# Cross-attention of a decoder layer: queries and keys projected apart, scores with context tokens on partitions

## The diff under test

The second stage takes over the order of the first, in steps of one pair of heads. The product of the query and key weights is dropped; Wq and Wk are split in a high and a low part, and queries (512 columns) and keys (308 columns) of a pair are projected in each step. Scores come out with the context tokens on partitions, as two row tiles of 64 rows in plain fp32, so that the exponentials serve as weights of the value product without a transpose. The values carry a column of ones, whose product is the sum of the exponentials; VectorE divides the result by it, and the result (instead of the probabilities) is transposed. Values of a group are projected in three blocks of 103, 103 and 102 rows instead of four of 77, copied to `v_rows`, and moved from there to their place by DMA. The DMAs' 12 pieces a group are issued from the SP queue.

```diff
-        m_hi, m_lo = sb("m_hi", [D, NH, D], F32R), sb("m_lo", [D, NH, D], F32R)
+        wq2_hi, wq2_lo = sb("wq2_hi", [D, INNER], F32R), sb("wq2_lo", [D, INNER], F32R)
+        wk2_hi, wk2_lo = sb("wk2_hi", [D, INNER], F32R), sb("wk2_lo", [D, INNER], F32R)
...
-        T_JOBS = ((0, 0, 4), (0, 1, 5), (1, 0, 2), (1, 1, 3), (2, 0, 4), (3, 0, 5), (2, 1, 4), (3, 1, 5))
+        T_JOBS = ((0, 0, 4), (0, 1, 5), (1, 0, 2), (1, 1, 3))
...
-                    def m_product(n):
...
+                    def move(half, j, n):
+                        sp.wait_ge(misc2, n)
+                        for r, b, c, k in v_segments(j):
+                            sp.dma_start(v2[c:c + k, b, half * NP:(half + 1) * NP, 0:HD],
+                                         v_rows[r:r + k, half, j, :].rearrange("r (h d) -> r h d", d=HD))\
+                              .then_inc(v_in[half], 16)
...
-                    def divide(u, q):
-                        rows = e[:, q % 2].rearrange("s b (h c) -> s (b h) c", c=C)
-                        pool.wait_ge(inverted, u + 1)
-                        pool.tensor_tensor(rows, rows, rsum[:].broadcast_to([128, GB * QH, C]), ALU.mult)\
-                            .then_inc(p_ready, 1)
...
+                    def v_step(half, j, i):
+                        if i is not None:
+                            pe.wait_ge(misc2, i)
+                        s, c = slice(v_cut[j], v_cut[j + 1]), slice(half * HALF, (half + 1) * HALF)
+                        three(PS[0:v_cut[j + 1] - v_cut[j], V_BANKS[j] if i is None else B_MISC, :], ctn_hi[:, s],
+                              ctn_lo[:, s], wv2_hi[:, c], wv2_lo[:, c]).then_inc(v_mm, 1)
+
+                    def q_step(p, i, hi, lo, begin=False):
+                        if not begin:
+                            pe.wait_ge(k_ev, i)
+                        c = slice(p * 128, (p + 1) * 128)
+                        three(PS[:, B_QK, :], wq2_hi[:, c], wq2_lo[:, c], hi[:], lo[:]).then_inc(q_proj, 1)
+
+                    def k_step(p, i, hi, lo):
+                        pe.wait_ge(q_ev, i + 1)
+                        c = slice(p * 128, (p + 1) * 128)
+                        three(PS[:, B_QK, 0:GC], wk2_hi[:, c], wk2_lo[:, c], hi[:], lo[:]).then_inc(k_proj, 1)
+
+                    def scores(p, i, begin=False):
+                        pe.wait_ge(q_ev, i + 1)
+                        pe.wait_ge(k_ev, i + 1)
+                        if begin:
+                            pe.wait_ge(misc2, N_PRO)
+                        else:
+                            pe.wait_ge(s_ev, 2 * i)
+                        for b in range(GB):
+                            for h in range(2):
+                                r = slice(h * HD, (h + 1) * HD)
+                                mm = pe.matmul(PS[0:C, B_A + h, b * S:(b + 1) * S], k_sb[r, p % 2, b * C:(b + 1) * C],
+                                               q_sb[r, p % 2, b * S:(b + 1) * S], start=True, stop=True)
+                        mm.then_inc(s_mm, 1)
+
+                    def values(p, i, begin):
+                        if not begin:
+                            pe.wait_ge(norm_done, i)
+                        pe.wait_ge(clipped, i + 1)
+                        for h in range(2):
+                            for b in range(GB):
+                                for r in S_HALVES:
+                                    mm = pe.matmul(PS[r, B_O + h, b * (HD + 1):(b + 1) * (HD + 1)],
+                                                   e[:, p % 2, h, b * S + r.start:b * S + r.stop], v2[:, b, 2 * p + h, :],
+                                                   start=True, stop=True)
+                        mm.then_inc(av_done, 1)
+
+                    def ot_transposes(p, i, begin=False):
+                        pe.wait_ge(norm_done, i + 1)
...
+                    def fin_transposes(i, n):
+                        pe.wait_ge(acc_evac, n)
+                        pe.wait_ge(misc2, i)
+                        four_transposes(B_MISC, lambda b: acc_sb[:, b * S:(b + 1) * S], fin_done)
...
                     def group(g, first, last):
...
+                            if two:
+                                q_step((p + 2) % NP, u + 2, *lat)
+                            if not (first and p < 3):
+                                if p == 3 and not first:
+                                    pe.wait_ge(acc_evac, g)
+                                wo_step((p - 3) % NP, u - 3)
+                            if p < NV:
+                                v_step(1, p, at(f"v1{p}"))
+                            elif 4 <= p < 4 + NV and not last:
+                                if p == 4:
+                                    pe.wait_ge(ctn_ready, g + 2)
+                                v_step(0, p - 4, at(f"v0{p - 4}"))
+                            if not (first and p < 2):
+                                ot_transposes((p - 2) % NP, u - 2, first and p == 2)
+                            if two:
+                                k_step((p + 2) % NP, u + 2, *ct)
+                            if p == 3 and not last:
                                 ct_transposes(g + 2, at("ct"))
+                            if p == 3 and not first:
+                                fin_transposes(at("fin"), g)
+                            if p == 4 and not last:
+                                lt_transposes(g + 2, at("lt"))
+                            if p == 6 and not first:
                                 ft_transposes(g, at("ft"))
+                            if p == 7 and not first:
+                                ffn(at("ff"))
+                            if one:
+                                scores((p + 1) % NP, u + 1)
+                            if p in (0, 4):
+                                pe.wait_ge(v_in[p // 4], V_MOVES * (g + 1))
+                            values(p, u, first and p == 0)
...
+                            exp_step(p, u, first and p < 2)
+                            if two:
+                                q_copy((p + 2) % NP, u + 2)
+                            if p < NV:
...
+                                v_ev(1, p, n + p + 1, B_MISC)
...
+                            if not (first and p < 2):
+                                ot_hi_step(u - 2, first and p == 2)
+                            if two:
+                                k_copy((p + 2) % NP, u + 2)
...
+                            if p == 2 and not first:
+                                acc_to_sbuf(g)
+                            if p == 3 and not last:
                                 cy_step(g + 2)
+                                ct_hi_step(use(g, first, last, "ct"))
...
+                    def clip(p, i):
+                        dve.wait_ge(s_ev, 2 * i + 2)
+                        rows = e[:, p % 2].rearrange("c h s -> c (h s)")
+                        dve.tensor_scalar(rows, rows, EXP_HI, EXP_LO, ALU.min, ALU.max).then_inc(clipped, 1)
...
+                        dve.reciprocal(rden[:], o[:, :, :, HD:HD + 1]).then_inc(rden_done, 1)
+                        dve.wait_ge(rden_done, i + 1)
...
+                        dve.tensor_tensor(on[:, p % 2].rearrange("s b h d -> s h b d"), o[:, :, :, 0:HD],
+                                          rden[:].broadcast_to([128, 2, GB, HD]), ALU.mult).then_inc(norm_done, 1)
```

More of the change, by code:

```diff
@@ L620, in group @@
                                 ffn_copy()
-                            if first and p in (5, 6):
-                                high_split(act, split_b[p - 5:p - 4])
+                            if first and 3 <= p < 7:
+                                high_split(act, split_b[p - 3:p - 2])
                     act.wait_ge(zeroed, 3)
@@ L832, in bsem, with v_segments @@
                 return pb.enter_context(nc.semaphore(name))
+            NV = 3
+            v_cut = [-(-GC * j // NV) for j in range(NV + 1)]
+            VR = max(v_cut[j + 1] - v_cut[j] for j in range(NV))
+            def v_segments(j):
+                t, found = v_cut[j], []
+                while t < v_cut[j + 1]:
+                    n = min(v_cut[j + 1], (t // C + 1) * C) - t
+                    found.append((t - v_cut[j], t // C, t % C, n))
+                    t += n
+                return found
+            V_MOVES = 16 * sum(len(v_segments(j)) for j in range(NV))
             cy = bsb("b_cy", [D, GC])
@@ L838, in decoder_layer @@
             lat_hi, lat_lo = bsb("b_lat_hi", [D, W], F32R), bsb("b_lat_lo", [D, W], F32R)
[L839 to L846, removed]
@@ L867, in decoder_layer @@
+            v_mm = bsem("b_v_mm")
+            v_in = [bsem(f"v_in{half}") for half in range(2)]
+            ones2 = bsem("ones2")
             misc2 = bsem("misc2")
-            acc2_ev, fin2_mm = bsem("acc2_ev"), bsem("fin2_mm")
             ct_mm, cthi_done, ctn_ready, ct_cur = bsem("ct_mm"), bsem("cthi_done"), bsem("ctn_ready"), bsem("ct_cur")
-            lt_mm = bsem("lt_mm")
```

(211 more changed lines are left out.)

398 lines of the change are left out of this document (114 added, 284 removed).

## What the kernel has to compute

```python
x = x + linear_attention(layernorm(x))                    # first stage
# second stage, from here:
lat = layernorm(layernorm(x)) * ln_l_w + ln_l_b           # 64 x 128 x 128
ctx = layernorm(ctx_1024) * ln_c_w + ln_c_b               # 64 x  77 x 128
q = (lat @ Wq).reshape(b, n, 16, 64)
k, v = split(ctx @ Wkv)                                   # each 64 x 77 x 16 x 64
attn = clip(einsum('bhnd,bhsd->bhns', q, k) / 8, -11, 11)
out = einsum('bhns,bhsd->bhnd', softmax(attn), v)
x = x + out.reshape(b, n, 1024) @ Wo + bo
x = x + layernorm(x) @ sign(weight).T
```

## The kernel as it stood

| what | value |
|---|---|
| time, median of 3 | 1483.35 us (1483.33 to 1484.01) |
| the profiled execution: time, span | 1483.56 us, 1481.8 us |
| TensorE matmul, busy | 1446.6 us (98% of the span) |
| TensorE weight load, busy | 1219.8 us (82%) |
| VectorE, busy | 1042.0 us (70%) |
| ScalarE, busy | 1056.3 us (71%) |
| GpSimd, busy | 442.1 us (30%) |
| granted clock, mean | 0.991 |

### Profiler output for the unedited kernel

The page is one execution under the profiler, slowest core; times in us unless marked ns, Lnnn a source line. Parts: engine busy times, 40 slices in busy tenths (PEclk is TensorE's granted clock), DMA queues, the critical chain, the costliest instruction groups (busy, mean ns, idle before and its releaser), DMA issues. The chain is left out here.

```text
span 1481.8 us, 38330 instructions
## 1 busy us (share of the span) xinstructions
PE 1446.6 (98%) x14177; PEld 1219.8 (82%) x14177; DVE 1042.0 (70%) x2450; ACT 1056.3 (71%) x2130; POOL 442.1 (30%) x331
## 2 busy tenths in 40 slices
PE   8999999999999999999979999999999999999996
PEld 6788888888888888888858888888888888888885
DVE  5777676767666767677757777777777777777763
ACT  6776766676667676667647777787777877777773
POOL 2222222222222222222224443323334343343411
PEclk9999999999999999999989999999999999999998
DMA  7200000000000000000000000000000000000000
GB/s 230 70 2 0 0 0 0 0 0 0 0 0 0 0 0 0 0 0 0 2 1 1 2 7 7 7 7 7 7 0 7 7 7 7 7 7 0 7 8 15
DMA packets 21020, 15.66 MB, mean 11 GB/s; under 512 B 1339, under 2 KB 18683, under 8 KB 20987
## 3 DMA queue, kind: packets, MB, share of 16 engines
q1 hardware_dynamic: 20827, 15.18, 3.6%
q10 hardware_dynamic: 160, 0.03, 0.0%
HBM read 11.01 MB, written 4.19 MB: 10 GB/s over the span
## 5 line engine op out<-in xcount | busy, mean ns | idle before, releaser
L674 POOL TENSOR_TENSOR a_fq<-a_e_q,a_r_q 128x512 f32<-128x512 f32 x128 | 164.5, 1285 | 540.1 <-ACT a_e_q L556 540.1
L912 POOL TENSOR_TENSOR b_e<-b_e,b_rsum 128x1232 f32<-128x1232 f32 x64 | 144.0, 2251 | 452.1 <-DVE b_rsum L1295 452.1
L553 ACT ACTIVATE a_r_q<-PS 128x512 f32<-128x512 f32 x128 | 76.7, 599 | 220.0 <-PE PS L337 220.0
L729 DVE TENSOR_TENSOR a_ot_lo<-PS,a_ot_hi 128x512 fp32r<-128x512 f32 x128 | 88.5, 691 | 182.3 <-ACT a_ot_hi L575 182.3
L712 DVE TENSOR_TENSOR a_am<-PS,causal 128x512 f32<-128x512 f32 x256 | 164.1, 682 | 9.6 <-PE PS L412 8.9
L412 PEld LDWEIGHTS PS<-a_fq,a_fk 64*128 64x128 f32 x2048 | 124.6, 187 | 40.4 <-issue 40.4
L412 PE MATMUL PS<-a_fq,a_fk 64*128 64x128 f32 x2048 | 149.1, 285 | 0.1
L423 PE MATMUL PS<-a_v,a_am 128*64 128x65 f32 x4096 | 147.6, 225 | 0.2 <-DVE a_on L724 0.2
L1149 ACT ACTIVATE b_e<-PS 128x308 f32<-128x308 f32 x256 | 104.7, 427 | 60.4 <-PE PS L936 60.4
L1273 DVE TENSOR_TENSOR b_g_lo<-PS,b_g_hi 128x308 fp32r<-128x308 f32 x256 | 113.4, 477 | 43.0 <-ACT b_g_hi L1121 39.3
L423 PEld LDWEIGHTS PS<-a_v,a_am 128*64 128x64 f32 x4096 | 129.8, 138 | 15.9 <-DVE a_on L724 0.5
(11 more groups left out here) (191 smaller groups left out, 3647.4 us busy)
## 6 DMA issues: line engine op xcount, KB each, us to landing
out_x<-X SPq DMA_DIRECT2D x16, 256.0 KB, 2.3
CX<-in_ctx SPq DMA_DIRECT2D x1, 2464.0 KB
X<-in_x SPq DMA_DIRECT2D x1, 768.0 KB, 9.0
rawv<-in_L_attn_Wq SPq DMA_DIRECT2D x1, 512.0 KB, 4.0
rawo<-in_L_attn_Wk SPq DMA_DIRECT2D x1, 512.0 KB, 5.7
CX<-in_L_attn_Wv SPq DMA_DIRECT2D x1, 512.0 KB, 6.7
CX<-in_L_xattn_Wq SPq DMA_DIRECT2D x1, 512.0 KB, 7.5
CX<-in_L_xattn_Wkv SPq DMA_DIRECT2D x1, 512.0 KB, 8.1
```

The source lines that it names most:

```text
L674: pool.tensor_tensor(fq[:, p % 2], e_q[:], r_q[:], ALU.add).then_inc(fq_done, 1)
L912: pool.tensor_tensor(rows, rows, rsum[:].broadcast_to([128, GB * QH, C]), ALU.mult)\
```

## Measured

The edit hardly moved the run time (+0.46%).

The changed kernel takes 1491.07 us (median; 1489.42 to 1491.68) against 1484.01 us before (1483.33 to 1484.93): a ratio of 1.0046, 95% interval 1.0031 to 1.0060. It is slower by 7 us, or 0.5%. The forecast was 1489 us, leaning to slower, with a range from 1466 to 1507.

The account below looks back on a forecast made before the run. TensorE was taken to bound both stages. A second-stage group came to 42.9 us plus a 0.8 us wait, 43.7 against 43.46, about 4 us more for 16; start changes about cancel. Forecast 1489 us, range 1466 to 1507.

Parts of the forecast that it names:

- TensorE's stream bounds the stage: Both stages: TensorE, busy 98% of the span, bounds the kernel, so its stream in a second-stage group was counted.
- none of this lay on the path: Other engines: probabilities' transposes and their copies, GpSimd's division and row sums vanish, none of it on the path; no size given.
- The first stage as a model for the new one: Second stage: first stage's step of 5.61 us, eight making 44.88 us, less and plus differences, gives 42.9 us a group.
- The four sets of transposes and the ffn: Second-stage group: four sets of four transposes at 0.36 us each add 1.4 us, the ffn's eight products about 0.9.
- The scores with 77 weight columns in place of 128: Second-stage scores, 1.09 us a block in the first stage: estimated 0.1 us less each, 0.8 us for eight.
- The keys: Second-stage key projection: 0.88 us on 512 columns, estimated 0.62 on 308, so 2.1 us less for eight.
- The new wait: Step 3: result's transposes wait until ScalarE, after copying the keys, clears the bank shared with the context's; 0.8 us a group.
- The values' part: Second-stage value projections: one fewer in two of eight steps, 0.70 us each, 1.40 us off a group.
- The start: Start: 16 transposes and 16 weight products go, about 3 us; the second stage's longer start gives about as much back.
- The sum itself: Second-stage groups: 43.7 us against 43.46, about 0.25 us more a group, 4 us for 16.
- The strongest way to the other side: Second stage: scores stream gapless at about 0.85 us, bank cleared in time; group about 41.7 us, kernel 1457; 0.30 chance faster.

## Looking back

### Why the prediction was right

The main cause of the outcome: in the second stage TensorE's stream sets the time, and the rebuilt stage streams no shorter than the old one, 43.45 against 43.14 us a group; what makes it slower is mostly one new wait, 0.81 us a group against 0.32 us of idle time before, in which TensorE stands before the transposes of the attention result until ScalarE has copied the context's transposes out of the bank that both use. With the result's transposes moved behind the next scores, and nothing else changed, the kernel took 1478.2 us instead of 1491.1, and so was 0.4% faster than before (ratio 0.9964) instead of 0.5% slower.

Point by point:

- That TensorE's stream bounds the stage was right. Two of three passes of the query projection left out took 58.8 us off the kernel, and 128 times 0.46 us is 58.9. VectorE, ScalarE and GpSimd together lost 322 us of busy time by the change (1042.0 to 938.0, 1056.3 to 970.4, 442.1 to 310.0). That none of this lay on the path was nearly right: with the division on GpSimd went TensorE's old wait for VectorE, 0.32 us a group, 4.7 us in 15 groups.
- The first stage as a model for the new one was right: a step of the same order, 5.61 us there, less the known differences. The group was put at 42.9 us without the wait; the run with the result's transposes moved had 43.38, and no idle time. Three terms were off and partly cancelled. The four sets of transposes and the ffn were put at 2.3 us, and were 3.12: three of the sets stand right before a scores block and take 0.58 to 0.59 us there, not 0.36. The scores with 77 weight columns in place of 128 were to gain 0.8 us a group, and gained 0.5: a block went from 1.09 to 1.03 us. The keys were put at 0.62 us a step and took 4.41 us in eight, 0.55 each.
- The new wait was named and sized right: 0.8 us expected, 0.81 measured, in 14 groups. Its reason was right in part. The two sets of transposes in one bank made it, but ScalarE's copy of the keys, which was to delay the clearing, accounts for at most 0.15 us; 0.61 us is the clearing copy itself. Its removal brought more than its idle time, 0.88 us a group, since the context's transposes, which stood before it, took 0.36 instead of 0.43 us.
- The values' part was counted right in sign and nearly in size: 1.40 us a group were to come off for two projections fewer. Putting the four blocks back, on top of the moved transposes, cost 1.50 us a group, 1.39 of it in the projections, and 24.4 us in the kernel, which was then 1.3% slower than the old one even without the wait. The DMA's small packets did not show in any row of TensorE.
- The start was put at 3 us less, given back by a longer start of the second stage, and so it came: the last output product of the first stage begins 2.3 us earlier (757.75 and 755.44 us), and from there to the first transposes of an attention result it takes 3.1 us more (71.32 and 74.46, with one of the new waits in it). The 13 groups that follow take 10.2 us more (565.06 and 575.29). The rest, to the last product, takes 3.7 us less (83.84 and 80.09), which the prediction did not have; its cause was not taken apart. Together this is 7.3 us, and the span grew by 7.4.
- That 1489 us came within 2 us is in part luck. The sum itself gives 4 us more than before, 1487 us; no term stands for the rest. A group was to take 0.24 us more and took 0.80, and the end that was left out gave a third of the groups' loss back.
- The strongest way to the other side had two halves: scores that stream without a gap at 0.85 us a block, and a bank that is cleared in time, for 1457 us together. The first did not come about: no run shows a block below 1.03 us. The second did not either, but was the half that decides: forced by the order of the work, it alone turned the loss into a gain.

The two row tiles are worth their alternation: with the four sequences of one head before those of the other, a scores block took 1.53 us instead of 1.03, and the kernel 63 us more. Whether the weight loads or the products overlap was not told apart. The Trainium skill, in TensorEngine Tiling (Array Packing), section Theoretical Speedup, gives up to 2x for a dimension of at most 64; this case's traces stay below that bound, with 1.53 / 1.03 = 1.49 between the two orders, for plain fp32 and 128 columns.

### What to carry to other kernels

Where one engine streams nearly without a gap, count a rebuilt stage as the sum of its blocks on that engine, from start to start in a stage that already has the same order; work taken from the others is no gain by itself: here 322 us of it took away 4.7 us of waits. Look in the new order for two uses of one PSUM bank that stand next to each other: the second one waits for the copy between them, here 0.81 us for a copy of 0.61, and a block of the stream that needs neither, put in between, hides the wait, as the 1.03 us of scores did here. A projection over 512 columns took 0.69 to 0.70 us with 77, 103 or 128 rows of result, so uneven blocks that fill the rows and are sorted by DMA afterwards can pay: here 24.4 us for two projections a group.

### What was not expected of the hardware

The clip of the exponentials, 1024 elements a partition from SBUF to SBUF in fp32 with two constants, took as long on VectorE as a subtraction of two tensors of 512 elements. VectorE's timeline of the changed kernel:

```profile
1004.28 0.68 DVE L1240 TENSOR_SCALAR b_e<-b_e 77x1024 f32<-77x1024 f32 x1
1006.07 0.69 DVE L1254 TENSOR_TENSOR b_ot_lo<-PS,b_ot_hi 128x512 fp32r<-128x512 f32 x1 [1.12 <-ACT b_ot_hi L1095]
1007.38 0.48 DVE L1230 TENSOR_TENSOR b_ctn_lo<-b_cy,b_ctn_hi 128x308 fp32r<-128x308 f32 x1 [0.62 <-ACT b_ctn_hi L1095]
```

The Trainium skill says in VectorE: DVE Perf Modes, section Mode 2×_2P, that an fp32 operation with a constant, from SBUF to SBUF, can read one tensor through both ports and so run at twice the rate of one with two tensors; this trace agrees, with 0.68 us for 1024 elements beside 0.69 for 512 (of the latter one operand lies in PSUM) and 0.48 for 308 with both operands in SBUF.

The last of these rows, the low part of the context, took 1.81 us in the kernel before, where GpSimd's division of the probabilities ran beside it. These are the timelines of VectorE and GpSimd there.

```profile
1012.21 1.81 DVE L1262 TENSOR_TENSOR b_ctn_lo<-b_cy,b_ctn_hi 128x308 fp32r<-128x308 f32 x1 [0.85 <-ACT b_ctn_hi L1121]
1011.44 2.25 POOL L912 TENSOR_TENSOR b_e<-b_e,b_rsum 128x1232 f32<-128x1232 f32 x1 [5.00 <-DVE b_rsum L1295]
```

At the start of that kernel's second stage, before the first division, the same subtraction took 0.48 us. The end of the long subtraction is what TensorE waited for in its old wait of 0.32 us a group. That wait went with the division; no run takes the division out alone.

A plain fp32 weight load of 77 columns took 143 ns where one of 128 took 187. This is the load row of the first stage of the changed kernel (busy us, mean ns, idle us before); that of the second has 111.5 us and 143 ns.

```profile
L395 PEld LDWEIGHTS PS<-a_fq,a_fk 64*128 64x128 f32 x2048 | 124.3, 187 | 41.0 <-issue 41.0
```

The 16 loads of a scores block, 2.3 us one by one, lie within a block of 1.03 us, so they overlap each other or the products. Together they cover 0.10 us less with 77 columns (0.97 and 0.87 us a block), and the block became 0.06 us shorter. What sets the pace of a block is not shown.
